# Expert stage of a graph-attention and mixture-of-experts kernel: dense result tiles merged on VectorE, x turned on ScalarE

**Profiler page.** The page is one execution under the profiler, slowest core; times in us unless marked ns, Lnnn a source line. Parts: engine busy times, 40 slices in busy tenths (PEclk is TensorE's granted clock), DMA queues, the critical chain, the costliest instruction groups (busy, mean ns, idle before and its releaser), DMA issues.

```text
span 506.8 us, 14452 instructions
## 1 busy us (share of the span) xinstructions
PE 406.3 (80%) x3419; PEld 370.3 (73%) x3420; DVE 395.4 (78%) x2084; ACT 290.5 (57%) x902; POOL 318.0 (63%) x345
## 2 busy tenths in 40 slices
PE   6779999999999847699998999899988999983000
PEld 4678888888999634598988888888878889883000
DVE  6799999999999964377777777677676777672695
ACT  3778888888999720044544555445444455441581
POOL 1007777777777777067777777777677777776000
PEclk9989999999999976799999999999999999997555
DMA  6899998698448476333433343333333332220999
GB/s 171 240 239 266 340 318 256 177 244 163 103 120 262 114 208 179 71 80 89 106 97 91 96 99 91 92 92 100 89 94 87 88 92 64 54 49 2 329 348 317
DMA packets 102519, 77.50 MB, mean 153 GB/s; under 512 B 11338, under 2 KB 95579, under 8 KB 102483
## 3 DMA queue, kind: packets, MB, share of 16 engines
q1 hardware_dynamic: 91554, 59.66, 46.9%
q0 software_dynamic: 10240, 17.09, 10.6%
q10 hardware_dynamic: 688, 0.33, 0.3%
HBM read 47.12 MB, written 38.40 MB: 169 GB/s over the span
## 4 chain that ended last, share of the span: by engine, by line
DVE 25%; issue 23%; DMA 19%; POOL 18%; DVEq 6%; PE 4%; ACT 1%; POOLq 1%; SPq 1%; ACTq 0%
DMA expert_results<-tok,dest 12%; POOL early_rows L438 10%; DVEq L259 5%; POOL expert_results L446 5%; POOL late_rows L438 3%; DVE x_all L959 3%; DVE scratch L677 2%; DVE tok L949 2%; DVE x_all L965 2%; DMA early_rows<-tok,dest 2%; DVE tok L739 2%; DMA x_all<-x 1%; DVE scratch L753 1%; DVE stats L703 1%; DVE scratch L690 1%
## 5 line engine op out<-in xcount | busy, mean ns | idle before, releaser
L446 POOL DMA_INDIRECT expert_results<-tok,dest x192 | 189.4, 986 | 73.3 <-issue 53.3
L574 ACT ACTIVATE wide<-bank,bias 128x128 f32<-128x128 f32 x384 | 120.3, 364 | 143.2 <-PE bank L1137 137.8
L1137 PE MATMUL bank<-wide 128*128 128x128 f32 x768 | 121.2, 281 | 17.0 <-DVE wide L921 16.8
L1155 PE MATMUL bank<-w,wide 128*128 x768 | 120.5, 280 | 4.0 <-issue 1.4
L1137 PEld LDWEIGHTS bank<-wide 128*128 128x128 f32 x768 | 102.0, 193 | 23.4 <-DVE wide L921 23.3
L1155 PEld LDWEIGHTS bank<-w,wide 128*128 128x128 f32 x768 | 101.6, 193 | 9.6 <-issue 9.6
L438 POOL DMA_INDIRECT early_rows<-tok,dest x64 | 64.5, 1008 | 54.5 <-DVE dest L777 39.6
L949 DVE COPY tok<-bank 128x128 f32<-128x128 f32 x192 | 55.1, 287 | 26.1 <-DMA expert_results<-tok,dest 22.8
L438 POOL DMA_INDIRECT late_rows<-tok,dest x64 | 61.9, 968 | 20.2 <-issue 18.9
L913 DVE COPY wide<-bank 128x128 f32<-128x128 f32 x192 | 55.0, 286 | 20.2 <-PE bank L1130 17.6
L921 DVE COPY wide<-w1b 128x256 f32 x192 | 64.2, 335 | 0.1
(11 more groups left out here) (166 smaller groups left out, 721.1 us busy)
## 6 DMA issues: line engine op xcount, KB each, us to landing
tok<-late_rows SPq DMA_DIRECT2D x130, 66.0 KB
w1b<-L_ffn_W SPq DMA_DIRECT2D x8, 1024.0 KB, 9.0
w<-L_ffn_W SPq DMA_DIRECT2D x16, 512.0 KB
w1b<-expert_results SPq DMA_DIRECT2D x8, 1024.0 KB, 11.8
early_rows<-scratch SPq DMA_DIRECT2D x1, 4224.0 KB
late_rows<-scratch SPq DMA_DIRECT2D x1, 4224.0 KB
late_rows<-early_rows SPq DMA_DIRECT2D x64, 66.0 KB
out<-x_all SPq DMA_DIRECT2D x8, 512.0 KB, 6.0
```

The source lines that it names most:

```text
L446: pool.indirect_dma_start(out=ys, out_offset=bass.IndirectOffsetOnAxis(ap=ydest[k], axis=0), in_=yout[k % NB], in_offset=None, bounds_chec ...
L574: ins = nc.scalar.activation(hT[q][:, c, :], f_h[q][:, c, :], ACT.Relu, bias=bias[k % NB][:, c:c + 1])
L1137: ins = mm(f_h[q][:, c, :], wbuf[q][:, c * P:(c + 1) * P], xT[q], start=True, stop=True)
L1155: mm(f_y[k % NB], hT[k % 2][:, c, :], w2[:, bass.ds(e[k], 1), c, :], start=(c == 0), stop=False)
```

**Timings so far.**

- median of 3 runs: 508.38 us (508.23 to 511.48)
- the profiled execution: 508.81 us, span 506.8 us
- busy over the span: PE, DVE, ACT, POOL: 80%, 78%, 57%, 63%
- 20 to 230 us: PE, DVE, ACT, POOL busy of 210: 181.5, 184.5, 149.6, 136.3 us
- 268 to 460 us: PE, DVE, ACT, POOL busy of 192: 174.9, 143.0, 93.3, 145.5 us
- granted TensorE clock, 268 to 460 us: 1.00
- end of the last scatter's transfer into the expert regions (chain): 205.6 us
- start of the last transfer of expert results that the chain waits for: 465.69 us, 2.11 us

**Reference program.**

```python
def gnn(x, adj, W, a):                       # x: (32, 256, 128)
    h = x @ W
    e = leaky_relu(h @ a1 [:, :, None] + h @ a2 [:, None, :], 0.2)
    return elu(softmax(where(adj > 0, e, -9e15)) @ h)

def ffn(x, Wr, br, W1, b1, W2, b2):          # 64 experts, top 2
    xf = x.reshape(-1, 128)                  # 8192 tokens
    top, idx = top_k(xf @ Wr + br, 2)
    gates = softmax(top)
    combine = zeros((T, E)).at[arange(T)[:, None], idx].add(gates)
    out = 0
    for e in range(64):
        y = relu(xf @ W1[e] + b1[e]) @ W2[e] + b2[e]
        out = out + combine[:, e:e + 1] * y
    return out

x = x + gnn(layernorm(x), adj, W, a)
x = x + ffn(layernorm(x), Wr, br, W1, b1, W2, b2)
```

**Modification.** The expert rows now lie dense: the regions are read as runs that are strung together, and results go into 128 dense tiles of 128 results. A pair is a (result tile, expert) whose run meets the tile; there are up to 192. For each pair the products are computed as before, for 128 rows that are placed so that the result rows stand on their place in the tile; VectorE merges the rows of the pair into a tile `merge` by a predicated copy (129 columns: 128 results and the result's row number, which L916's operation now writes beside the product in PSUM), then copies `merge` into a slot of a ring of 64 result tiles (`results`; a slot more takes the pairs that are in the table past the last tile). GpSimd waits until the pairs that a tile needs are merged, casts the column of row numbers, and scatters: 128 scatters in place of 192. ScalarE copies the turned rows (was VectorE). VectorE's loop is written out for all pairs, and its word load reads two words for 15 pairs, once every 12 pairs; TensorE's reads 16 words in place of 8. The plan has more steps: more products and tables. In stage 1 the padding rows are written for one early and two late blocks, all right behind the second eighth of the weights, from a tile of zeros of four rows in a descriptor, and the order of weight loads changes.

```diff
-TILES = TOPK * NT + NE
+PAIRS = TOPK * NT + NE
+DENSE = TOPK * NT
+RING = 64
+NY = 8
...
-FILLS = 6 + 2 * NH
+FILLS = 9 + 2 * NH
+IOTAS = 14
...
-W1_AT, W2_AT, PADS_B_AT = (1, 3, 6, 8, 11, 13), (2, 5, 7, 10, 12, 15), MID
+W1_AT, W2_AT, PADS_B_AT = (1, 3, 9, 11, 14), (2, 4, 10, 13, 15), 2
...
-COPY_TURNS = 3
-TURNS = TILES // UN
+COPY_TURNS = 2
+TURNS = PAIRS // UN
+UND = 12
 AHEAD = 3
 NB = 4
 CHUNKS = 8
...
-    pads_a = xs_a.rearrange("(e r) w -> r e w", r=REG_A)[0:P, :, :]
-    pads_b = xs_b.rearrange("(e r) w -> r e w", r=REG_B)[0:P, :, :]
+    rows_a = xs_a.rearrange("(e r) w -> e (r w)", r=REG_A)
+    rows_b = xs_b.rearrange("(e r) w -> e (r w)", r=REG_B)
+    pads_a = rows_a[:, 0:P * ROW]
+    pads_b = [rows_b[:, i * P * ROW:(i + 1) * P * ROW] for i in (0, 2)]
...
-        yout = [tok[:, NB + i, 0:D] for i in range(NB)]
-        ydest = [dest[i][:, 0:1] for i in range(UN)]
+        results = scratch[:, :].rearrange("p (t d) -> p t d", d=D + 1)
...
         f_y = [bank[4 + i][:, 0:D] for i in range(NB)]
+        f_to = [bank[4 + i][:, D:D + 1] for i in range(NB)]
+        f_both = [bank[4 + i][:, 0:D + 1] for i in range(NB)]
...
             def load_pads(pads):
-                sp.dma_start(pads, pad[:, None, :].to_broadcast([P, NE, ROW])).then_inc(pads_out, 16)
+                sp.dma_start(pads.rearrange("e (q n) -> q e n", q=P // 4),
+                             zeros[:, None, :].to_broadcast([P // 4, NE, 4 * ROW])).then_inc(pads_out, 16)
...
                 load_w1(q)
                 sp.wait_ge(o_done, W2_AT[q])
                 load_w2(q)
-            sp.wait_ge(o_done, PADS_B_AT)
-            load_pads(pads_b)
+                if q + 1 == PADS_B_AT:
+                    for pads in pads_b:
+                        load_pads(pads)
...
-            for k in range(NB):
-                sp.wait_ge(y_out[k], 16 * TILES // NB)
-            sp.wait_ge(fed[NB - 1], TILES // NB)
+            for k in range(NY):
+                sp.wait_ge(y_out[k], 16 * DENSE // NY)
+            sp.wait_ge(fed[NB - 1], PAIRS // NB)
...
-            pool.iota(start_col[:, 0:1], pattern=[[0, 1]], base=PAD_A, channel_multiplier=REG_A, **exact)\
-                .then_inc(iota_done, 1)
-            pool.iota(start_col[:, 1:2], pattern=[[0, 1]], base=PAD_B, channel_multiplier=REG_B, **exact)\
-                .then_inc(iota_done, 1)
-            pool.memset(back[:, 0:1], 0.0).then_inc(iota_done, 1)
-            pool.iota(tnum[:, :], pattern=[[1, TILES]], base=0, channel_multiplier=0, **exact)\
-                .then_inc(iota_done, 1)
+            pool.iota(tnum, pattern=[[1, PAIRS]], base=0, channel_multiplier=0, **exact).then_inc(iota_done, 1)
+            pool.wait_ge(fill_done, FILLS)
+            half_columns = ((start_col[:, 0:1], PAD_A, REG_A, PAD_A, REG_A), (expert_b[:, :], 0, 1, 0, 1),
+                            (start_col[:, 1:2], 0, 0, PAD_B, REG_B),
+                            (start_col[:, 2:3], PAD_A, REG_A, NE * REG_A + PAD_B, REG_B))
+            for i, (column, base_a, by_a, base_b, by_b) in enumerate(half_columns):
+                pool.wait_ge(iota_done, 6 + 2 * i)
+                pool.iota(column[0:NE, :], pattern=[[0, 1]], base=base_a, channel_multiplier=by_a, **exact)\
+                    .then_inc(iota_done, 1)
+                pool.wait_ge(iota_done, 7 + 2 * i)
+                pool.iota(column[NE:P, :], pattern=[[0, 1]], base=base_b, channel_multiplier=by_b, **exact)\
+                    .then_inc(iota_done, 1)
 
             for g in range(NG):
                 q = g % NR
+                if g == MID:
+                    pool.wait_ge(pads_out, 16 * 3)
                 pool.wait_ge(dest_done, g + 1)
                 for i in range(GT):
                     for k in range(TOPK):
...
                             in_=rows[q][:, i, :], in_offset=None,
                         ).then_inc(scattered[q], 16)
...
-            def scatter(counts, k):
-                wait_tile(pool, y_done, counts, k, apart=True)
+            pool.wait_ge(need_done, 1)
+            pairs = pool.alloc_register("pairs")
+            for t in range(DENSE):
+                if t % UN == 0:
+                    pairs_of = words_of(mybir.EngineType.Pool, need[0:1, t:t + UN], PAIRS)
+                if t >= NY:
+                    pool.wait_ge(y_out[t % NY], 16 * (t // NY))
+                pool.reg_alu(pairs, pairs_of[t % UN], 1, ALU.max)
+                wait_apart(pool, merged, pairs)
+                pool.tensor_copy(result_at[:, t % RING:t % RING + 1], results[:, t % RING, D:D + 1])                    .then_inc(cast_done, 1)
+                pool.wait_ge(cast_done, t + 1)
                 pool.indirect_dma_start(
-                    out=ys, out_offset=bass.IndirectOffsetOnAxis(ap=ydest[k], axis=0),
-                    in_=yout[k % NB], in_offset=None, bounds_check=TOPK * T - 1, oob_is_err=False,
-                ).then_inc(y_out[k % NB], 16)
-
-            with pool.Fori(0, TURNS, 1) as u:
-                counts = counts_of(pool, u)
-                for k in range(UN):
-                    scatter(counts, k)
+                    out=ys, out_offset=bass.IndirectOffsetOnAxis(ap=result_at[:, t % RING:t % RING + 1], axis=0),
+                    in_=results[:, t % RING, 0:D], in_offset=None, bounds_check=TOPK * T - 1, oob_is_err=False,
+                ).then_inc(y_out[t % NY], 16)
 
         @block.scalar
...
+            def turned(k):
+                nc.scalar.copy(xT[k % 2], f_xT[k % 2]).then_inc(xT_in[k % NB], 1)
+
+            for k in range(AHEAD):
+                act.wait_ge(x_turned[k], 1)
+                turned(k)
+
...
                         ins = nc.scalar.activation(hT[q][:, c, :], f_h[q][:, c, :], ACT.Relu,
                                                    bias=bias[k % NB][:, c:c + 1])
                     ins.then_inc(hid_done[k % NB], 1)
+                    if not last or k + AHEAD < UN:
+                        wait_tile(act, x_turned, counts, k + AHEAD)
+                        turned(k + AHEAD)
...
+            dve.wait_ge(tables_ps, 1)
+            nc.vector.tensor_tensor(pair_tile[:, :], tnum[0:1], bank[1][0:1, 256:256 + PAIRS], ALU.subtract)\
+                .then_inc(table_t, 1)
+            nc.vector.tensor_copy(pair_at[:, :, 0], bank[1][0:1, 0:PAIRS]).then_inc(table_e, 1)
+            dve.wait_ge(tables_ps, 3)
+            nc.vector.tensor_scalar(pair_row[:, :], bank[2][0:1, 0:PAIRS], float(P), None, ALU.mult)\
+                .then_inc(table_r, 1)
+            dve.wait_ge(table_t, 1)
+            nc.vector.tensor_scalar(pair_tile, pair_tile, DENSE + RING - 1, None, ALU.bitwise_and)\
+                .then_inc(table_t, 1)
+            for i in range(NR):
+                dve.wait_ge(scattered[i], GT * TOPK * 16 * NG // NR)
+            dve.wait_ge(table_t, 2)
+            nc.vector.tensor_scalar(pair_at[:, :, 1], pair_tile, RING, None, ALU.min).then_inc(table_t, 1)
+            dve.wait_ge(tables_ps, 2)
+            nc.vector.tensor_copy(cole, col[:, 0:NE]).then_inc(keep_done, 1)
+            nc.vector.tensor_scalar(keep, bank[6][:, 0:PAIRS], part_share[:, :], None, ALU.is_gt)\
+                .then_inc(keep_done, 1)
+            nc.vector.tensor_scalar(met, tnum[:, 1:DENSE + 1], tile_f[:, :], 0.0, ALU.subtract, ALU.max)\
+                .then_inc(met_done, 1)
+            dve.wait_ge(met_done, 1)
+            nc.vector.tensor_scalar(met, met, back[:, 0:1], None, ALU.min).then_inc(met_done, 1)
             dve.wait_ge(gate_exp, 1)
             nc.vector.tensor_scalar(gate[:, 0, :], gate[:, 1, :], 1.0, None, ALU.add).then_inc(gate_add, 1)
-            dve.wait_ge(table_ps, 1)
-            nc.vector.tensor_scalar(tile_r[:, :], bank[1][0:1, 256:256 + TILES], float(P), None, ALU.mult)\
-                .then_inc(table_r, 1)
-            nc.vector.tensor_copy(tile_e[:, :], bank[1][0:1, 0:TILES]).then_inc(table_e, 1)
+            dve.wait_ge(tables_ps, 4)
+            nc.vector.tensor_copy(need, bank[7][0:1, 0:DENSE]).then_inc(need_done, 1)
             dve.wait_ge(gate_add, 1)
             nc.vector.reciprocal(gate[:, 0, :], gate[:, 0, :]).then_inc(gate_rec, 1)
             dve.wait_ge(gate_rec, 1)
             nc.vector.tensor_tensor(gate[:, 1, :], gate[:, 0, :], gate[:, 1, :], ALU.mult).then_inc(gates, 1)
-            dve.wait_ge(table_e, 1)
+            dve.wait_ge(table_t, 3)
+            dve.wait_ge(keep_done, 2)
...
+            words = pair_at.rearrange("o p w -> o (p w)")
+
+            def words_from(p):
+                last = min(p + UND + AHEAD, PAIRS)
+                regs = words_of(mybir.EngineType.DVE, words[0:1, 2 * p:2 * last], RING)
+                return {q: (within(regs[2 * (q - p)], 0, NE - 1), regs[2 * (q - p) + 1]) for q in range(p, last)}
+
+            def destination(p):
+                e = word[p][0]
+                dve.wait_ge(x_turned[p % NB], p // NB + 1)
                 nc.vector.scalar_tensor_tensor(
```

(153 more changed lines are left out.)

162 lines of the change are left out of this document (88 added, 74 removed).

**After the run.** The edit cost 5.2% of the run time.

The changed kernel takes 536.81 us (median of 4 runs, 533.0 to 538.02) beside 508.98 us for the kernel before: a ratio of 1.0525, with a 95% interval of 1.0458 to 1.0592. It is slower by about 28 us.

What follows compares the result with a forecast made beforehand. The loop from transpose to relu to product, not GpSimd, was to bound the expert stage: 1.17 us a pair, 225 us, 23 us less. With about 4 us given back for plan and set-up, it predicted 490 us, range 476 to 509 us.

Steps and rivals of the forecast that it cites:

- 1.17 us for each of 192 pairs: Expert stage: loop of 1.15 us plus mostly hidden VectorE word loads, taken as 1.17 us a pair, 225 us, 23 us less.
- GpSimd sets the pace, and TensorE alone would need 1.11 us a tile: Expert stage before the change: GpSimd's 192 scatters at 1.29 us make 248 us; TensorE's 192 tiles would make 213 us.
- TensorE's work stays as it is: Expert stage, TensorE: the change leaves its work at 192 products.
- VectorE's word load takes 1.5 us, mostly hidden: Expert stage, VectorE: 16 loads of 30 words at 1.5 us, 0.13 us a pair, mostly hidden by feeding ahead.
- the strongest way to a slower kernel: VectorE becomes the limit: 30 words in 3.5 us, 1.37 us a pair, kernel 525 us; slower by over 1% had chance 0.15.
- ScalarE's copy stands in the loop, 1.15 us a pair: Expert stage: the turning copy on ScalarE joins the loop from transpose to relu to product, about 1.15 us a pair.
- GpSimd needs 1.65 us a scatter, 211 us in all: Expert stage, GpSimd: 128 scatters, each with a small cast, at 1.65 us make 211 us, so GpSimd no longer sets the pace.
- The longer plan and set-up give back about 4 us: Ahead of the first scores and behind the last scatters into the expert rows: longer set-up and plan cost about 4 us.

**Why the prediction was wrong.**

**What made the kernel slower.** TensorE's loop grew longer, by its own word load and by ScalarE's copy, and GpSimd, which the change was to relieve, had been the limit by a small margin only. From the first to the last product with W2 the kernel before took 247.2 us and the changed one 269.6 us. Giving TensorE a table with only the expert numbers (8 words a load in place of 16) brought that stretch to 259.0 us and the kernel from 536.81 to 524.85 us; giving x's turning copy back to VectorE brought the stretch to 257.1 us and the kernel to 524.7 us; both together, with GpSimd's cast moved one tile ahead so that it could not get in the way (alone that took 2 us, inside the intervals), brought the stretch to 249.0 us and the kernel to 515.52 us. Those edits account for 20.6 of the 22.4 us by which the stage grew (for 16.2 of 19.6 us from the 17th to the 185th pair, where the first pairs, which vary from one execution to another, are left out). The rest of the 28 us is a later start: the first product with W2 came 8.5 us later.

The forecast was 490 us, from 1.17 us for each of 192 pairs, 225 us in all. The 1.17 us came true between word loads. But the intervals between the W2 products in which an engine reads its words are longer: in the changed kernel they add 25.8 us at 23 loads of TensorE and 17.8 us at 15 loads of VectorE to 191 intervals of 1.17 us. These are the terms that the sum put at nothing, or nearly so.

**GpSimd sets the pace, and TensorE alone would need 1.11 us a tile.** The first half was right: the scatters of the kernel before stand back to back at 1.29 us, and VectorE waits for them to free its buffers (14.4 us from 240 to 440 us). The second half was the step that failed first. 1.11 us was TensorE's time between its gaps, not its time a tile. The starts of the W2 products in the kernel before show it over one turn of eight tiles: intervals of 1.11, 1.12, 1.11, 1.11, 1.41, 1.21, 2.13 and 1.11 us, in all 10.31 us, which is 1.29 us a tile. The long ones are where TensorE and VectorE read their words, as these rows of the kernel before show (start us, us, engine, instruction, idle before):

```profile
346.04 0.61 PE L1155 MATMUL bank<-w,wide 128*128 x4
...
347.46 0.71 PE L1155 MATMUL bank<-w,wide 128*128 x4
...
350.14 0.71 PE L1137 MATMUL bank<-wide 128*128 128x128 f32 x4 [0.76 <-DVE wide L921]
```

The first interval is the 1.42 us of TensorE's load, and at 350.14 TensorE has waited 0.76 us for VectorE's weights. Part of that wait is GpSimd's pace, handed on by VectorE. An early turn, in which the scatters held VectorE for 0.22 us ahead of its word load and not for 0.57 us as here, shows how little:

```profile
244.69 0.71 PE L1155 MATMUL bank<-w,wide 128*128 x4
...
247.01 0.71 PE L1137 MATMUL bank<-wide 128*128 128x128 f32 x4 [0.40 <-DVE wide L921]
...
254.64 0.71 PE L1155 MATMUL bank<-w,wide 128*128 x4
```

These eight tiles took 9.95 us, 1.24 us a tile. By this one turn, 192 tiles would have taken TensorE about 239 us (an estimate) beside GpSimd's 248 us: taking GpSimd out of the way could give back some 9 us and not 35. The kernel with all three edits (8 words, x on VectorE, cast ahead) agrees: there GpSimd waits for results, and the stretch is 249.0 us, no shorter than before, though with VectorE's longer word loads in it. Instead of 192 times 1.11 us (213 us) as what TensorE could do, the sum had to be 192 times 1.11 us and the word loads.

**TensorE's work stays as it is.** The products did, but the diff lets TensorE read two words for each pair and use one. Each of its 24 loads grew from 0.59 to 1.12 us, and the idle time ahead of the products with W2 that no semaphore ends from 1.4 to 19.7 us. This term was left out of the sum altogether, and it cost 10.6 us of the stretch (7.4 us from the 17th to the 185th pair) and 12 us of the kernel. The Trainium skill, "DMA: Bandwidth & Descriptors", section "Latency and other measured facts", gives a floor of about 600 ns for a tensor load; the 0.59 us for 8 words on TensorE agree, GpSimd's 0.57 us lie a little under it, and the 1.12 us for 16 and VectorE's 2.39 us for 30 show that here the time grows with the words.

**VectorE's word load takes 1.5 us, mostly hidden.** It took 2.39 us, and was not hidden: at one, TensorE's interval is 2.8 to 3.2 us (2.3 us at the last, shorter one) where it is otherwise 1.17 us, so a load cost up to 2 us of TensorE's time (and 0.5 to 0.9 us where TensorE had just stood for its own load: intervals of 1.66 to 2.02 us). Feeding three pairs ahead did not hide it. The code gives a reason that no run tested: the weights of pair p + 3 are copied only after the product of pair p was merged, into two buffers. Reading 12 pairs at a time in place of 8 did not lower the loss much: 0.09 us a pair, and 0.14 us in the run with the three edits, where before it was 0.13 us a tile, a part of it GpSimd's pace. No run shortened this load, so what it would give back is open. It was named as the strongest way to a slower kernel, with a pair of 1.37 us and 525 us (with the 4 us of set-up that the forecast counts, its own terms come to 527 us). The way was real, and the measured pair was 1.41 us (269.6 us over 191 intervals), but TensorE's own load and ScalarE's copy brought it there, not VectorE's load alone.

**ScalarE's copy stands in the loop, 1.15 us a pair.** The mechanism was right, and the size nearly: 1.17 us. Each copy starts when TensorE's transpose is done, the two relus (0.63 us) follow it, and TensorE's next products with W2 wait for them. With x turned on VectorE the interval is 1.11 us again. What was wrong was to count it as 1.17 us against GpSimd's 1.29 us, and not as 0.06 us more on TensorE's 1.11 us, which carries the word loads on top. Over the intervals without a word load that is about 7 us; the rest of the 12.5 us by which the stretch fell lies at the word loads, where TensorE's interval fell from about 2.35 to 1.91 us. With the 8 words and the cast ahead already in place, the copy alone is worth 10.9 us (259.9 to 249.0 us). It had room on VectorE.

**GpSimd needs 1.65 us a scatter, 211 us in all.** A scatter and its cast took 1.95 us, since 0.78 us pass between the end of the cast and the scatter that waits for it on the same engine. 128 of them and 16 word loads make 259 us, more than the 248 us that 192 scatters took before. The change did not relieve GpSimd at all; it only was not felt, since TensorE had become slower still. With x turned on VectorE and nothing else, GpSimd was the limit (a stretch of 257.1 us). With the cast one tile ahead and TensorE's 8 words as well it no longer was: it waited 38.1 of 200 us for results.

**The longer plan and set-up give back about 4 us.** The start came 8.5 us later. 2.8 us of that were there at the last scatter of rows (issued at 205.81 us, before at 203.05 us), and 5.8 us arose behind it. There SyncE's row loads waited for its copies of left rows (early rows that fill no tile) into the late regions. These copies began 3.0 us later than before and had three eighths of the weights to issue in between in place of two, about 5 us each; the last one ended at 214.5 us. With the weights of stage 1 in the old order and one of the two late padding blocks left out, the first row load came 3.8 us behind the last scatter in place of 9.7 us, and the kernel took 531.04 us. Behind it stands a second hold, which that run showed: 26 products that only hold TensorE's clock (4.7 to 5.7 us), which now start only after the last scatters have landed. With this hold in place, the old order and the 8 words together took 523.88 us where 518 to 520 us were expected, 1 us less than the 8 words alone.

The first W2 products came anywhere from 218.7 to 225.0 us in executions that do the same in stage 1, which is why the stretch is the better measure of the two edits. In the two latest, those with x turned on VectorE, the last scatter of rows was issued only at 209.8 us. In both, TensorE waited 1.4 to 1.6 us for VectorE around 113 us, and its granted clock was 0.50 (1.2 GHz) from 116 to 120 us; the other executions show 1.00 (2.4 GHz) from 100 to 150 us. What stays open is the 2.8 us at the last scatter of rows, and which part of the stage 1 edit counts.

**What to carry to other kernels.**

An engine that runs without a gap is not alone at the limit until the period of its neighbours is counted with their gaps: take the average over a whole turn, not the interval between two good tiles. When work is moved off such an engine, count for every engine in the loop what the new bookkeeping adds, register loads above all: here their time grew with the number of words, the engine stood idle meanwhile (VectorE 2.40 us), and a table that is read for one of its two columns cost nearly twice (1.12 against 0.59 us). An operation that an idle engine could take may still stand between two steps of the critical loop; ask what it delays before asking whether there is room.

**What the runs showed of the hardware.**

A register load took 0.59 us for 8 words and 1.12 us for 16 on TensorE; 0.61 us for 8 words, 1.30 us for 11, 1.80 us for 24 and 2.39 us for 30 on VectorE; 0.57 us for 8 on GpSimd. In these rows the time goes by groups of eight words begun, 0.56 to 0.65 us each, and not by the word: three words more than eight cost VectorE 0.69 us. It is not all: SyncE's load of 8 words took 0.53 us in the expert stage and 1.8 us between its copies in stage 1, and no run shows why. On GpSimd an operation on one column took 0.20 us, but the scatter that waits for its result started 0.78 us after its end.
